# Router ranking from one difference and one comparison per pair of experts, with the gating steps issued later on VectorE

**Trace summary.** One profiled execution on the slowest core, in us unless ns is written; L12 is line 12 of the kernel. 1 busy time (PEld: TensorE's weight loads), 2 busy tenths in 40 slices (PEclk: granted clock), 3 DMA queues, 4 the chain that ended last, 5 costly groups with the idle time before them and its releaser, 6 DMA issues.

```text
span 340.4 us, 6690 instructions
## 1 busy us (share of the span) xinstructions
PE 311.6 (92%) x1960; PEld 271.0 (80%) x1960; DVE 292.9 (86%) x639; ACT 243.2 (71%) x876; POOL 232.6 (68%) x351
## 2 busy tenths in 40 slices
PE   7568679999999999999999999999999999889893
PEld 6447568888988888788888898889878888777772
DVE  4699969788989998999899998999899988977763
ACT  3569867877876787777776787688777777667531
POOL 5779999878885777757784778577785785345200
PEclk9699989999999999999999999999999999999999
DMA  5931130000100010001000010001000100001000
GB/s 138 345 118 30 41 108 0 2 1 15 33 3 0 16 49 0 3 15 49 0 0 3 16 46 0 0 15 46 0 0 0 32 2 0 2 1 34 0 0 33
DMA packets 6794, 10.19 MB, mean 30 GB/s; under 512 B 1008, under 2 KB 5488, under 8 KB 6768
## 3 DMA queue, kind: packets, MB, share of 16 engines
q1 hardware_dynamic: 6768, 9.88, 8.8%
HBM read 8.83 MB, written 1.05 MB: 29 GB/s over the span
## 4 chain that ended last, share of the span: by engine, by line
PE 61%; DVE 19%; POOL 7%; issue 6%; ACT 5%; DMA 1%; DVEq 0%; SPq 0%; POOLq 0%; ACTq 0%
PE ps_tr L1053 6%; PE ps_pT L1053 5%; PE ps_o L1048 4%; PE ps_s L1048 4%; PE ps_s L1050 3%; PE ps_s L1049 3%; PE ps_o L1050 3%; PE ps_o L1049 3%; DVE qprod L727 3%; PE ps_q L1048 3%; PE ps_q L1050 3%; PE ps_q L1049 3%; PE ps_pT L1050 3%; PE ps_pT L1049 3%; PE ps_pT L1048 3%
## 5 line engine op out<-in xcount | busy, mean ns | idle before, releaser
L630 ACT ACTIVATE probs<-ps_s,sbias,qscale 128x256 f32<-128x256 f32 x124 | 68.7, 562 | 36.7 <-DVE sbias L827 36.7
L698 DVE TENSOR_TENSOR pT_lo<-ps_pT,pT_hi 128x512 fp32r<-128x512 f32 x64 | 43.9, 685 | 8.5 <-ACT pT_hi L515 8.2
L252 POOL TENSOR_TENSOR qrot<-qprod 128x256 f32<-128x256 f32 x31 | 22.9, 738 | 40.8 <-DVE qprod L727 40.8
L515 ACT ACTIVATE pT_hi<-ps_pT 128x512 fp32r<-128x512 f32 x64 | 38.1, 595 | 10.6 <-PE ps_pT L1053 10.1
L1053 PE MATMUL ps_pT<-ident,probs 128*128 128x128 f32 x256 | 38.9, 275 | 4.5 <-DVE probs L857 3.0
L727 DVE TENSOR_TENSOR qprod<-ps_q,q_tab 128x1024 f32<-128x1024 f32 x32 | 39.0, 1219 | 2.9 <-PE ps_q L1050 1.5
L1048 PE MATMUL ps_s<-kT_lo,qT_hi 128*128 128x256 f32 x128 | 38.6, 302 | 1.7 <-DVE qT_lo L698 1.6
L820 DVE TENSOR_REDUCE ps_o<-ps_s 128x2 f32<-128x512 f32 x62 | 40.0, 688 | 0.0
L1048 PE MATMUL ps_o<-w_lo,aT_hi 128*128 128x256 f32 x128 | 39.7, 310 | 0.0
L1053 PEld LDWEIGHTS ps_pT<-ident,probs 128*128 128x128 f32 x256 | 30.4, 141 | 11.3 <-DVE probs L857 4.9
L442 POOL TENSOR_TENSOR probs<-probs,rsums_pool 128x512 f32<-128x512 f32 x31 | 32.9, 1060 | 6.4 <-DVE rsums_pool L1002 6.1
(11 more groups left out here) (192 smaller groups left out, 1004.8 us busy)
## 6 DMA issues: line engine op xcount, KB each, us to landing
w_raw<-in_weights SPq DMA_DIRECT2D x10, 512.0 KB, 4.7
x_ln<-in_x SPq DMA_DIRECT2D x8, 128.0 KB, 2.0
ctx_raw<-in_ctxT SPq DMA_DIRECT2D x8, 128.0 KB, 2.3
x_res<-in_x SPq DMA_DIRECT2D x8, 128.0 KB, 2.0
out<-later_tokens SPq DMA_DIRECT2D x8, 128.0 KB, 1.9
ffn_in_w<-in_experts_in SPq DMA_DIRECT2D x1, 136.0 KB, 7.1
norm_w<-in_norms SPq DMA_DIRECT2D x1, 128.0 KB, 6.4
up_w<-in_experts_out SPq DMA_DIRECT2D x1, 128.0 KB, 7.8
```

What stands on the lines that cost most here:

```text
L515: return a_.activation(dst, src, ACT.Copy)
L630: ins = a_.activation(probs[:, h, :], ps_s[h // 2][:, (h % 2) * KEYS:(h % 2 + 1) * KEYS], ACT.Exp, bias=sbias[:, h:h + 1], scale=qscale[:, ...
L698: return v_.tensor_tensor(dst, src, hi.bitcast(F32), ALU.subtract)
```

**Starting point.**

| what | value |
|---|---|
| time, median of 3 runs | 341.5 us |
| the profiled execution: time, span | 342.1 us, 340.4 us |
| TensorE (PE) busy | 311.6 us, 92% |
| VectorE (DVE) busy | 292.9 us, 86% |
| ScalarE (ACT) busy | 243.2 us, 71% |
| GpSimd (POOL) busy | 232.6 us, 68% |
| chain that ended last | PE 61%, DVE 19%, POOL 7%, issue 6%, ACT 5% |
| granted TensorE clock | 9 tenths or more in 39 of the 40 slices |

**Computes.**

```python
# attention: B=8, S=128, D=256, 16 query heads, 4 key/value heads, head size 128
x = x + attention(layernorm(x), ctx)
# experts: E=8, K=2, I=16, on h_in = layernorm(x)
logits = einsum('bth,eh->bte', h_in, router_w)
weights = softmax(logits)
top_w, top_idx = top_k(weights, 2)            # ties: the lower index wins
gate = weights * sum(one_hot(top_idx, 8), axis=-2)
a = silu(einsum('bth,eih->beti', h_in, down_w))
x = x + einsum('beth,bte->bth', einsum('beti,ehi->beth', a, up_w), gate)
```

**Change tried.** The ranking used two comparisons per pair of experts (greater, and equal), a product of the equal ones with a mask of earlier experts, a sum, and a reduction. It now takes the difference of the two logits, compares it with a constant per pair (-1.2e-38 where the other expert is earlier, 0 elsewhere), and reduces. The steps are renumbered from seven to six; the scale of the expert output is made after the gated activations. In a full slot the first two steps stand behind the low halves of keys and attention, the rest between the operations after them. `add_experts` waits for the scale by itself.

```diff
-            link(g_.memset(earlier[:, :, :], 1.0))
-            g_.affine_select(out=earlier[:, :, :], in_=earlier[:, :, :], compare_op=ALU.is_gt, fill=0.0, base=0,
+            link(g_.memset(tie_edge[:, :, :], -1.2e-38))
+            g_.affine_select(out=tie_edge[:, :, :], in_=tie_edge[:, :, :], compare_op=ALU.is_gt, fill=0.0, base=0,
...
                 if gating:
                     silu(g - s)
-                    gate_step(g - s, 0)
...
                     q_products(g + 1, p if s < 3 else 1 - p)
...
-                if gating:
-                    gate_step(g - s, 1)
                 if n < GROUPS:
                     reciprocals(g, 0)
...
-                if gating:
-                    gate_step(g - s, 2)
                 if early_att(n):
                     att_low(g)
                 if n < GROUPS:
...
                     reciprocals(g, 1)
-                if gating:
-                    gate_step(g - s, 3)
...
                 if gating:
-                    gate_step(g - s, 4)
+                    gate_step(g - s, 0)
+                    gate_step(g - s, 1)
...
-                if gating:
-                    gate_step(g - s, 5)
                 if n + 1 < GROUPS:
                     q_low(g + 1)
                 if gating:
-                    gate_step(g - s, 6)
+                    gate_step(g - s, 2)
...
                 if n < GROUPS:
                     p_low(g, 0)
+                if gating:
+                    gate_step(g - s, 3)
                 if s == 3 and b + 1 < B:
                     v_low(g - s + KV, 1 - p, 1)
+                if gating:
+                    gate_step(g - s, 4)
...
                 if n < GROUPS:
                     p_low(g, 1)
+                if gating:
+                    gate_step(g - s, 5)

             def add_experts(g, b):
                 dve.wait_ge(s_y, g - KV)
+                dve.wait_ge(s_f, (g - KV) * 2)
...
                 p_low(g, 0)
-                gate_step(first, 3)
                 p_low(g, 1)
...
-                for step in (4, 5, 6):
+                for step in (3, 4, 5):
                     gate_step(g - KV, step)
...
-                for step in range(4):
+                for step in range(3):
                     gate_step(g, step)
                 silu(g)
-                for step in range(4, 7):
+                for step in range(3, 6):
                     gate_step(g, step)
...
                 if step > 0:
-                    dve.wait_ge(s_f, (g - KV) * 2 + (2 * KV if step == 6 else step))
+                    dve.wait_ge(s_f, (g - KV) * 2 + min(step, KV))

                 if step == 0:
-                    mine = logits[:, :].unsqueeze(2).to_broadcast([P, NE, NE])
-                    other = logits[:, :].unsqueeze(1).to_broadcast([P, NE, NE])
-                    v_.tensor_tensor(beats[:, :, :], other, mine, ALU.is_gt)
-                    v_.tensor_tensor(ties[:, :, :], other, mine, ALU.is_equal).then_inc(s_f, 1)
+                    v_.tensor_tensor(lead[:, :, :], logits[:, :].unsqueeze(1).to_broadcast([P, NE, NE]),
+                                     logits[:, :].unsqueeze(2).to_broadcast([P, NE, NE]),
+                                     ALU.subtract).then_inc(s_f, 1)
                 if step == 1:
-                    v_.tensor_tensor(ties[:, :, :], ties[:, :, :], earlier[:, :, :], ALU.mult).then_inc(s_f, 1)
+                    v_.tensor_tensor(beats[:, :, :], lead[:, :, :], tie_edge[:, :, :], ALU.is_gt).then_inc(s_f, 1)
                 if step == 2:
-                    v_.tensor_tensor(beats[:, :, :], beats[:, :, :], ties[:, :, :], ALU.add).then_inc(s_f, 1)
+                    v_.tensor_reduce(rank[:, :], beats[:, :, :], AX.X, ALU.add).then_inc(s_f, 1)
                 if step == 3:
-                    v_.tensor_reduce(rank[:, :], beats[:, :, :], AX.X, ALU.add).then_inc(s_f, 1)
-                if step == 4:
                     v_.reciprocal(lrec[:, :], lsum[:, :])
                     v_.scalar_tensor_tensor(gate[:, :], rank[:, :], 1.5, lexp[:, :],
                                             ALU.is_lt, ALU.mult).then_inc(s_f, 1)
-                if step == 5:
-                    v_.tensor_tensor(y_scale[:, :], lrec[:, :], half_rstd[:, :], ALU.mult).then_inc(s_f, 2 * KV - 5)
-                if step == 6:
+                if step == 4:
                     v_.tensor_tensor(act_g[:, :, :], silu2[:, :, :],
                                      gate[:, :].unsqueeze(2).to_broadcast([P, NE, NI]), ALU.mult).then_inc(s_gate, KV)
+                if step == 5:
+                    v_.tensor_tensor(y_scale[:, :], lrec[:, :], half_rstd[:, :], ALU.mult).then_inc(s_f, KV)
```

More of the change, by code:

```diff
@@ L78, in xattn_ffn @@
         neg_half = sb("neg_half", [P, 8])
-        earlier = sb("earlier", [P, NE, NE])
+        tie_edge = sb("tie_edge", [P, NE, NE])
         ln_eps = sb("ln_eps", [P, 1])
@@ L157, in xattn_ffn @@
         beats = sb("beats", [P, NE, NE])
-        ties = sb("ties", [P, NE, NE])
+        lead = sb("lead", [P, NE, NE])
         rank = sb("rank", [P, NE])
```

**Forecast.** TensorE, busy 92% of the span, was taken to bound the loop. From 341.5 us, 2.8 us in the loop and 0.6 us at the end were subtracted, giving 338.1 us, range 336.9 to 340.8.

**Effect.** New time over old: 0.9878, so faster.

The changed kernel takes 337.58 us (median of 4 runs, 336.85 to 338.13), the kernel before, on the same chip, 341.62 us (4 runs, 341.33 to 342.01). The ratio is 0.9878, 95% interval 0.9858 to 0.9898: 4.0 us faster.

The account below looks back on a forecast made before the run.

Parts of the forecast that it names:

- The wait and what held it: Six full gating slots: query transposes wait 3.5 us for the keys' low half, held back by ranking, its sum by GpSimd.
- The ceiling: In the loop: at most 3.5 us to win, as TensorE's own work is the limit once the wait is covered.
- The share that is given back: Loop: only 2.8 of 3.5 us taken; difference and comparison precede the queries' low half (0.46 us idle), four steps follow.
- The other side that the prediction named: Six slots: GpSimd holds up the comparison, next score maxima some 0.7 us later, about 4 us lost; slower, chance 0.07.
- disorder: In the slower case's 342.3 us: "a little disorder" added beside the loop's loss and the end's 0.6, without a figure.
- The end: Last gating, on the chain: one comparison and product go, 0.38 us, the output scale leaves, about 0.25 us; 0.6 us won.

**Why the prediction was right in its sum, and where a step missed.**

**The main cause.** The kernel became faster because TensorE no longer waits, once in every fourth slot, for the low half of the keys. What held that half up was one small operation ahead of it on VectorE: the sum of two ranking tiles took 0.74 us instead of the 0.22 us that it takes at the end of the kernel, as it ran until GpSimd had rotated the queries. That rotation was itself 0.47 us late, since a comparison of the ranking, held up by GpSimd in the same way (0.48 us instead of 0.22), stood ahead of the query products. With the sum and the reduction alone moved behind the low halves, and all other ranking left where it was, the kernel took 338.2 us against 343.0 us before on the same chip, and the wait was gone. With the comparison of the changed kernel put back into the rotation, it took 0.71 instead of 0.22 us, and of the 0.63 us won in each period (from one gating to the next, four slots; 36.97 us before, 36.34 after) 0.2 us were lost again. It was not more because the rotation stayed early: the low half of the keys began 0.22 us later than in the changed kernel, against 0.86 us in the kernel before.

**The wait and what held it: right, one part unseen.** The prediction read from the trace that ranking stood ahead of the keys' low half and that the sum was held up by GpSimd. Both were borne out: the half starts when its high half is ready (0.39 us idle before it), and TensorE's listed wait went from 3.5 us to nothing. That the second comparison also delayed the rotation, and with it the end of the sum, the prediction did not say. The Trainium skill says the same of this hold-up ("SBUF — State Buffer", section "SBUF: two separate sides"): VectorE and GpSimd share a pair of ports under an exclusive lock, which a VectorE operation with two SBUF inputs needs against a GpSimd operation that reads SBUF, and the one that comes second waits for the whole of the other's instruction. The traces here agree beside the rotation: the comparison ended 0.08 us behind it, the reduction (one input) kept its 0.21 us and the scaling of probabilities (one input in PSUM) its 0.69 us. They do not agree beside another GpSimd operation, a power of two small SBUF tiles. Timeline of the kernel before:

```profile
216.48 1.03 POOL L406 TENSOR_TENSOR qscale<-qve,neg_half 128x4 f32<-128x4 f32 x1
216.73 0.16 DVE L1033 TENSOR_TENSOR y_scale<-lrec,half_rstd 128x1 f32<-128x1 f32 x1
```

The scale has two inputs in SBUF and began 0.25 us behind the power, but took its usual 0.16 us, in all six slots. With the new places and the old ranking, the sum of two tiles took 0.25 us although it began 0.02 us into that power of 1.01 us. So how long an operation is held up depends on which GpSimd operation it meets, and not on the listed length of that one alone.

**The ceiling: wrong.** The prediction said that behind the wait TensorE's own work is the limit, so that the loop can give 3.5 us at the most. With the new ranking alone, at the old places, the stretch from the first gating to the last group went from 221.69 to 217.09 us, 4.6 us, and with the sum and the reduction alone moved to 216.91 us, 4.8 us. The 3.5 us of the wait list were too few, since they start at the modelled end of the transposes ahead (0.60 us), while the next can start 0.44 us after the first of them: in one slot the query transposes came 0.79 us earlier, not 0.63. Taken from the start of each gating they came 0.72 to 0.81 us earlier in five slots and 0.45 in the last, 4.3 us in all; where the other 0.3 to 0.5 us of these two kernels come from stays open.

**The share that is given back: too small, and for another reason.** The prediction took 2.8 us of 3.5 in the loop, 0.7 us given back, because the comparison would now delay the queries' low half, which had 0.46 us to spare. It did not: 0.46 us were still idle there, and the comparison took 0.23 us. The loop gave 3.36 us (221.69 to 218.33 us), 1.2 us less than with the new ranking alone. Of 0.80 us won at the query transposes, 0.68 was left at those of the next slot and 0.63 at the next gating, since the scale of the expert output now stands behind the last low half of the probabilities, meets GpSimd's low half of the context and takes 0.32 us; so the next slot's score maxima began 0.24 us after it began. With the scale alone put one place earlier it took 0.15 us and the period fell from 36.34 to 36.18 us. The other side that the prediction named (a held-up comparison, and later maxima) had the right mechanism with the wrong operation and size: the maxima came 0.16 us later, not 0.7. The slower time that it gave for that way, 342.3 us, does not follow from its figures: 341.5 + 4 - 3.5 - 0.6 is 341.4, and no row stood for the 0.9 us of disorder.

The last of the six intervals gave only 0.15 us (36.75 to 36.60). There the scale takes 0.15 us, and putting it earlier did not help (36.63 us); with the new ranking alone the interval is 36.33 us, with the sum and the reduction moved 36.20. The next slot's score maxima begin 9.71 us behind the start of the gating (the maximum of the logits) in the changed kernel and 9.41 and 9.39 in those two, where only the gated activations stand between the low halves. So in this slot the steps between the low halves are the likely cause; no run put them back alone.

That 2.8 us came near 3.36 is in part luck: the ceiling was 1.1 to 1.3 us too low and the loss at least 0.5 us too small, and the two offset each other.

**The end: 0.6 us predicted, 0.52 measured.** The chain lost one comparison and one product, and the scale left the way to the gated activations, as said. The scale brought 0.26 us, but comparison and product only 0.24 of the 0.38 us (from the maximum of the logits to the product with the tanh, 1.54 to 1.30 us). What came short is that ScalarE took over for a moment. Timeline of the changed kernel at its end:

```profile
330.75 0.36 ACT L669 ACTIVATE htanh<-ps_kv,half_rstd 128x128 f32<-128x128 f32 x1
330.92 0.22 DVE L1022 TENSOR_REDUCE rank<-beats 128x8 f32<-128x64 f32 x1
331.21 0.29 DVE L1005 SCALAR_TENSOR_TENSOR silu<-htanh,ps_kv 128x128 f32<-128x128 f32 x1
```

The product with the tanh starts 0.29 us behind the start of the reduction, just after the tanh has ended (331.11 us). In the kernel before it started 0.13 us behind the reduction, as the tanh had long been done. The ranking had become shorter than ScalarE's branch.

**The sum.** Predicted 338.1 us from 2.8 and 0.6 us; measured 337.6 us, from 3.4 in the loop, 0.1 around the last group and 0.5 at the end.

**What to carry to other kernels.**

An operation whose duration in one place is a multiple of its duration elsewhere may not be slow but wait inside its own span; look at what GpSimd does until just before it ends, and try to move it, or to give it one SBUF input, before making it shorter. Ask also what made the neighbour run just then: here the rotation that held up the sum ran 0.47 us late because of another operation that was held up. Before putting small steps behind the critical operation, look whether one of them meets such a neighbour in the new place too: here a one-column product cost 0.16 us a period. And a listed wait of TensorE can be too small: compare starts, since the end of the matmuls ahead is modelled.

**What the runs showed of the hardware.**

- VectorE operations of two SBUF inputs that met a GpSimd operation on 128x128 to 128x512, 0.3 us or more ahead of its end, ran until 0.00 to 0.09 us behind that end: the sum 0.74 us (before), the comparison 0.71 us (put into the rotation), against 0.22 us for both elsewhere. Even a product of 128x1 was held up, 0.32 us instead of 0.15.
- Beside GpSimd's power of 128x4, listed with 1.01 to 1.03 us, such operations were not held up to its end: the product of 128x1 took 0.16 us (before), the sum 0.25 us (old ranking in the new places).
- A reduction of one SBUF tile, a reciprocal, and a product with one input in PSUM were not held up beside the same GpSimd operations (0.21, 0.15 and 0.69 us).
- Four transposes of 128x128 on TensorE, shown as 0.60 us, let the next start 0.44 us after the first, at a granted clock of 1.00 (2.4 GHz) in that stretch.
- The first operation of VectorE, which waits for the first inputs, began between 4.23 and 5.67 us in the seven profiled executions; the kernel with the new places alone had the 5.67, and its first gating came at 100.93 us instead of 98.73.
